# A four-stage vision block on one core: attention steps placed by a table over the start of the pipeline

**Profiler page.** How to read it: one execution, slowest core, us unless ns; L and a number is a source line. 1 busy time by engine, 2 the same in 40 slices (tenths; PEclk the granted TensorE clock), 3 DMA queues, 4 the chain that set the end, 5 groups by cost and what they waited for, 6 DMA issues and landing times. The chain is left out here.

```text
span 1677.8 us, 25769 instructions
## 1 busy us (share of the span) xinstructions
PE 1269.9 (76%) x7988; PEld 594.3 (35%) x7988; DVE 1313.0 (78%) x1719; ACT 1047.0 (62%) x1940; POOL 1106.3 (66%) x1523
## 2 busy tenths in 40 slices
PE   3675768797978778796979787887969696767565
PEld 2442515243433434252524333343425242121212
DVE  2122478898988898998989898988889798979951
ACT  2235566768677676867676777767685767474522
POOL 2013376877767686868687786868686877877740
PEclk9768988899999999898989999998999998676765
DMA  2000569686968686767767687868677687778820
GB/s 69 1 13 7 159 171 258 179 234 176 247 184 228 190 230 193 207 204 188 229 176 234 184 239 195 223 189 220 195 213 203 174 232 205 230 205 234 237 71 7
DMA packets 212961, 303.35 MB, mean 181 GB/s; under 512 B 77196, under 2 KB 77400, under 8 KB 212696
## 3 DMA queue, kind: packets, MB, share of 16 engines
q1 hardware_dynamic: 212824, 301.70, 65.0%
HBM read 274.75 MB, written 20.97 MB: 176 GB/s over the span
## 5 line engine op out<-in xcount | busy, mean ns | idle before, releaser
L1279 POOL TENSOR_TENSOR hc<-hs,c_rep 128x512 f32<-128x512 f32 x512 | 655.3, 1281 | 313.1 <-DVE hs L1062 311.1
L1062 DVE TENSOR_TENSOR_SCAN hs<-bank,state,xd 128x512 f32<-128x512 f32 x512 | 651.6, 1275 | 51.5 <-issue 36.0
L808 ACT ACTIVATE bank<-dl,a_neg 128x512 f32<-128x512 f32 x512 | 350.3, 686 | 165.4 <-DVE hs L1062 118.5
L1053 DVE TENSOR_TENSOR xd<-xd,bank 128x512 f32<-128x512 f32 x512 | 336.5, 662 | 27.6 <-DMA xd<-xdel_rows 22.4
L548 PE MATMUL bank<-q_diag,k_heads 128*128 128x128 f32 x1024 | 189.9, 308 | 10.1 <-ACT shift L801 10.1
L548 PEld LDWEIGHTS bank<-q_diag,k_heads 128*128 128x128 f32 x1024 | 167.1, 198 | 83.1 <-issue 77.5
L538 PE MATMUL bank<-k_heads,q_diag 128*128 128x512 f32 x256 | 160.5, 712 | 40.5 <-ACT pv L801 19.9
L816 ACT ACTIVATE probsT<-bank 128x512 f32<-128x512 f32 x128 | 76.4, 597 | 174.9 <-PE bank L549 174.9
L457 PE MATMUL bank<-hc,wts 128*32 128x512 f32 x1024 | 175.4, 744 | 5.2 <-POOL hc L1279 5.2
L1080 DVE TENSOR_REDUCE neg_max<-bank 128x8 f32<-128x512 f32 x128 | 87.9, 687 | 99.7 <-PE bank L538 99.0
L739 PE MATMUL bank<-e,wts 64*64 64x512 f32 x368 | 63.5, 764 | 78.8 <-ACT e L986 78.8
(11 more groups left out here) (162 smaller groups left out, 2207.0 us busy)
## 6 DMA issues: line engine op xcount, KB each, us to landing
xd<-xdel_rows SPq DMA_DIRECT2D x512, 256.0 KB, 4.5
dl<-delta_rows SPq DMA_DIRECT2D x512, 256.0 KB, 4.1
delta_rows<-delta SPq DMA_DIRECT2D x16, 512.0 KB, 7.6
xdel_rows<-xdel SPq DMA_DIRECT2D x16, 512.0 KB, 5.7
xin<-in_x_dram SPq DMA_DIRECT2D x32, 128.0 KB, 2.6
q_diag<-rot SPq DMA_DIRECT2D x32, 128.0 KB, 2.8
out_dram<-res SPq DMA_DIRECT2D x256, 16.0 KB
k_heads<-rot SPq DMA_DIRECT2D x104, 16.0 KB
```

The costliest lines, as they stand in the source:

```text
L808: act.activation(decay_ps[n % 2][:, :], dl[:, n % 4, :], ACT.Exp, scale=a_neg[:, g:g + 1])\
L1053: dve.tensor_tensor(xd[:, n % 8, :], xd[:, n % 8, :], b_ps[:, :], ALU.mult).then_inc(injected.sem, 1)
L1062: dve.tensor_tensor_scan(hs[:, n % 4, :], decay_ps[n % 2][:, :], xd[:, n % 8, :], state[:, u:u + 1], ALU.mult, ALU.add).then_inc(scanned.s ...
L1279: pool.tensor_tensor(hc[:, n % 8, :], hs[:, n % 4, :], c_rep[:, BAND * h:BAND * h + BAND], ALU.mult)\
```

**Old kernel.**

| what | before |
|---|---|
| median of 3 runs | 1697.93 us (1687.25 to 1699.51) |
| profiled execution, its time | 1679.58 us |
| profiled execution, its span | 1677.8 us |
| PE busy | 1269.9 us, 76% |
| DVE busy | 1313.0 us, 78% |
| ACT busy | 1047.0 us, 62% |
| POOL busy | 1106.3 us, 66% |
| mean DMA rate | 181 GB/s |

**Task.**

```python
h = tok_ref(x)                          # 8x8 windows: qkv, rotary, softmax(q k) v over 8 heads, proj
h = h + mamba(layernorm(h))             # per image, 4096 positions in order
h = h + experts(layernorm(h))           # router, 6 experts of 3 layers, top 2 mixed

# inside tok_ref, per window
attn = softmax(q * scale @ swapaxes(k, -2, -1), axis=-1)
out = (attn @ v) ... @ proj_w.T + proj_b

# inside mamba
xn = x * rsqrt(mean(x * x) + RMS_EPS) * norm_w
x_branch, z = split(xn @ in_proj_w.T, 2)
x_branch = silu(conv1d(x_branch))
delta = softplus(x_branch @ projDelta_w.T + projDelta_b)
h = exp(delta * A) * h + (x_branch * delta) * B_t       # scan over positions, 16 states
y = (sum(h * C_t) + x_branch * D) * silu(z)
out = y @ out_proj_w.T + x
```

**Change tried.** A table now says which attention steps a slot holds; a slot may hold none, one or two. With `t = 32 c + n`: chunk 0's 32 steps begin at `c = -3`, `n = 24` (before: `n = 8`), chunk 1's at `c = -2`, `n = 24` (before: `n = 8`), chunk 2's first eight steps are in the last eight slots ahead of chunk 0's first scan and its other 24 in the first 18 slots of chunk 0's scans (before: 24 steps ahead of the first scan, eight after), and chunk 3's first 24 steps are in the other 14 slots of chunk 0's scans (before: in the last 24 slots of them). From `c = 1` on the order is the old one. The first normalizations of chunks 0 and 1 have their nine parts in consecutive slots, in those of the next attention's steps 0 to 7 and one more (before: spread over slots 8 to 29). Chunk 0's input load is issued ahead of the other setup loads, and the queue's copies of `rot` follow the steps. The work itself is the same.

```diff
@@ -296,7 +296,37 @@
         def attention_at(c, n):
 
 
-            return (c + 3, n - 8) if n >= 8 else (c + 2, n + 24)
+
+            t = SLOTS * c + n
+            if t < -72:
+                return []
+            if t < -40:
+                return [(0, t + 72)]
+            if t < -8:
+                return [(1, t + 40)]
+            if t < 0:
+                return [(2, t + 8)]
+            if t < 18:
+                return [(2, s) for s in range(8 + 4 * t // 3, 8 + 4 * (t + 1) // 3)]
+            if t < SLOTS:
+                return [(3, s) for s in range(12 * (t - 18) // 7, 12 * (t - 17) // 7)]
+            k, s = (c + 3, n - 8) if n >= 8 else (c + 2, n + 24)
+            return [(k, s)] if has(k) else []
+
+        def queries_at(k):
+
+            return {0: (-3, 29), 1: (-2, 29), 2: (-1, 29), 3: (0, 22)}.get(k, (k - 3, 13))
+
+        def normalized_at(c, n):
+
+            if c < 0:
+                if n == 0 and c == -1:
+                    return 0, 8
+                return (c + 2, n - 24) if c > -3 and n >= 24 else (-1, 0)
+            if c == 0 and n < 23:
+                return {0: (1, 8), 18: (2, 0), 19: (2, 1), 20: (2, 2)}.get(n, (-1, 0))
+            part = {8: 0, 9: 1, 10: 2, 23: 3, 25: 4, 26: 5, 27: 6, 28: 7, 29: 8}.get(n)
+            return (-1, 0) if part is None else (c + 2, part)
 
         def run(eng, body):
 
@@ -382,11 +412,12 @@
                     if has(c - 2) and 4 <= n < 8:
                         store(c - 2, 4 * (n - 4), 4 * (n - 3))
                     if has(c + 3):
-                        if n == 4:
+                        if n == 4 and past(c + 2):
                             load(c + 3)
-                        if 12 <= n < 14 and c + 3 >= FIRST_CHUNKS:
-                            heads(c + 3, 4 * (n - 12), 4 * (n - 11))
-                        if n == 13:
+                        at = queries_at(c + 3)[1]
+                        if n in (at - 1, at) and c + 3 >= FIRST_CHUNKS:
+                            heads(c + 3, 4 * (n - at + 1), 4 * (n - at + 2))
+                        if n == at:
                             queries(c + 3)
                     if has(c + 1):
                         if n == 19:
@@ -399,6 +430,7 @@
             bias = COL["rb1"][0]
             sp.dma_start(wts[:, :], packed[:, 0:N_KEPT]).then_inc(loaded, 16)
             sp.dma_start(once[:, 0:N_ONCE], packed[:, N_KEPT:N_KEPT + N_ONCE]).then_inc(loaded, 16)
+            load(0)
             at = SEL["w_sel"][0]
             src = select[0:2 * E, at:at + EP * 128]
             sp.wait_ge(setup_pool, 1)
@@ -756,13 +788,15 @@
                                  (W["wb_5"], c - 2) if has(c - 2) else None)
                 before_weights = (Bk["c0"], c + 1) if has(c + 1) else (G["h2_2"], c - 1)
                 for n in range(SLOTS):
-                    k, s = attention_at(c, n)
+                    steps = attention_at(c, n)
                     if has(c) and n == 14:
                         spread_b(c, odd, 1)
                     if has(c + 1) and n == 30:
                         spread_b(c + 1, 1 - odd, 0)
-                    if has(k):
+                    for k, s in steps:
                         attend_first(k, s)
+                        if (k, s) != steps[-1]:
+                            attend(k, s)
                     if has(c - 2):
                         experts(c - 2, SLOTS + n)
                     if has(c - 1) and n == 1:
@@ -775,7 +809,7 @@
                         experts(c - 1, n)
                     if has(c + 1):
                         prepare(c + 1, 1 - odd, n)
-                    if has(k):
+                    for k, s in steps[-1:]:
                         attend(k, s)
                     if has(c - 1):
                         layers(c - 1, n, before_layers)
...
@@ -1008,29 +1042,34 @@
 
             def body(c, odd):
                 for n in range(SLOTS):
-                    k, s = attention_at(c, n)
+                    steps = attention_at(c, n)
                     far = ahead(c, n, 2)
                     if far:
                         decay(*far)
                     if has(c - 1):
                         layers(c - 1, n)
-                    if has(k):
+                    for k, s in steps:
                         values_out(k, s)
+                        if (k, s) != steps[-1]:
+                            shift_out(k, s)
+                            attend(k, s)
+                            heads(k, s)
                     if has(c):
                         second(c, odd, n)
-                    if has(k):
+                    for k, s in steps[-1:]:
                         shift_out(k, s)
                     if has(c - 1):
                         experts(c - 1, n)
                     if has(c - 2):
                         experts(c - 2, SLOTS + n)
-                    if has(k):
+                    for k, s in steps[-1:]:
                         attend(k, s)
                         heads(k, s)
                     if has(c + 1):
                         prepare(c + 1, 1 - odd, n)
-                    if has(c + 2):
-                        normalize(c + 2, n)
+                    k, r = normalized_at(c, n)
+                    if has(k):
+                        normalize(k, r)
 
             act.wait_ge(loaded, 32)
             act.activation(a_neg[:, :], col("a_log"), ACT.Exp).then_inc(setup_act, 1)
...
@@ -1213,10 +1254,11 @@
                         experts(c - 2, odd, SLOTS + n)
                     if has(c + 1):
                         prepare(c + 1, n)
+                    for k, s in steps[-1:]:
+                        attend(k, s)
+                    k, r = normalized_at(c, n)
                     if has(k):
-                        attend(k, s)
-                    if has(c + 2):
-                        normalize(c + 2, n)
+                        normalize(k, r)
                     if has(c - 1):
                         experts(c - 1, 1 - odd, n)
 
...
@@ -1405,15 +1447,15 @@
 
             def body(c, odd):
                 for n in range(SLOTS):
-                    k, s = attention_at(c, n)
                     if has(c):
                         weigh(c, n)
                     if has(c - 1):
                         experts(c - 1, n)
+                    for k, s in attention_at(c, n):
+                        attend(k, s)
+                    k, r = normalized_at(c, n)
                     if has(k):
-                        attend(k, s)
-                    if has(c + 2):
-                        normalize(c + 2, n)
+                        normalize(k, r)
                     if has(c + 1):
                         prepare(c + 1, 1 - odd, n)
 
```

More of the change, by code:

```diff
@@ L851, in inv_root, with normalize @@
                 act.activation(st[:, to + 1, :], st[:, to, :], ACT.Exp, scale=-0.5).then_inc(mine.sem, 1)
-            def normalize(k, n):
-                if n == 23:
+            def normalize(k, r):
+                if r == 3:
                     act.wait_ge(ln1_pool.sem, ln1_pool.at(k, 2))
                     act.activation(sq[:, :, :], cen[:, :, :], ACT.Square, scale=ROOT).then_inc(ln1_act.sem, 1)
-                if n == 26:
+                if r == 5:
                     act.wait_ge(ln1_dve.sem, ln1_dve.at(k, 2))
                     inv_root(k, st_a, 2, 0, 3, 4, ln1_act, 2)
-                if n == 28:
+                if r == 7:
                     act.wait_ge(ln1_pool.sem, ln1_pool.at(k, 8))
@@ L1108, in attend, with normalize @@
                     dve.reciprocal(rec[:, :, :].unsqueeze(3), pv[:, :, :, HD:HD + 1]).then_inc(rec_ready.sem, 1)
-            def normalize(k, n):
+            def normalize(k, r):
                 st, done = st_a, ln1_dve
-                if n == 8:
+                if r == 0:
                     use = A["proj"]
@@ L1119, in normalize @@
                        .then_inc(use.drained, 1)
-                if n == 9:
+                if r == 1:
                     dve.wait_ge(A["proj"].drained, A["proj"].empty(k))
                     dve.tensor_reduce(st[:, 0, :], hid[:, :, :], X_AXIS, ALU.add).then_inc(done.sem, 1)
-                if n == 25:
+                if r == 4:
                     dve.wait_ge(ln1_act.sem, ln1_act.at(k, 1))
@@ L1301, in attend, with normalize @@
                         .then_inc(att_ready.sem, 1)
-            def normalize(k, n):
-                if n == 10:
+            def normalize(k, r):
+                if r == 2:
                     pool.wait_ge(ln1_dve.sem, ln1_dve.at(k, 1))
                     center(k, hid, st_a, cen, ln1_pool)
-                if n == 27:
+                if r == 6:
                     pool.wait_ge(ln1_act.sem, ln1_act.at(k, 4))
@@ L1313, in normalize @@
                     scale(k, cen, st_a[:, 6, :], lnx, ln1_pool)
-                if n == 29:
+                if r == 8:
                     pool.wait_ge(ln1_act.sem, ln1_act.at(k, 7))
```

**Outcome.** Slower: a run takes 0.61% more time than it did.

The changed kernel took 1702.0 us (median of 12 runs, 1692.67 to 1713.8), the kernel before 1692.97 us (median of 12 runs, 1684.22 to 1699.51) beside it on the same chips. The ratio is 1.0061 with a 95% interval of 1.0031 to 1.0091: slower by about 10 us. Every ratio here is of fast runs alone, and it can differ by up to 0.3% from the quotient of the two medians.

A forecast was written before the change was run, and what follows sets the result against it. The prediction took the way to the first scan, where steps wait on one another, as the bound. A first scan 28 us earlier less 15 us more in chunk 0's scans saves 13 us: 1685 us, range 1667 to 1700.

The forecast's parts named there:

- The way to the first scan, 28 us shorter: Ahead of chunk 0's scans: a net 16 attention steps leave this stretch, so the first scan comes about 28 us earlier.
- 21 us: From chunk 0's projection to its preparation: chunk 1's first eight steps with all the normalization take 21 us; preparation 32 us earlier.
- gave back 6 us: Between chunk 0's preparation and the first scan: 32 denser attention steps, ending with chunk 1's packed normalization, cost 6 us.
- The early load: At the kernel's start: issuing chunk 0's first load earlier may return 2 us.
- Packed normalizations: Ahead of the first scan: chunk 0's sits beside chunk 1's first eight steps, 21 us together; chunk 1's ends the later stretch.
- TensorE's added work, 24 us: In chunk 0's scans: about 6.5 more windows at 3.6 us add 24 us, making 84 us of TensorE alone, without values.
- 99 us for chunk 0's scans, 15 more: Chunk 0's scans, some 84 us before, take 99 us with the moved steps and the waits between steps.
- strongest way to the other side: In chunk 0's scans: paired steps stall in-order engines, about 3.7 us a slot; scans 118 us, kernel 1704 us; no separate chance.
- VectorE has room: In chunk 0's scans: VectorE, busy 65.37 us of some 84 us, can take the moved work.
- Nothing changes from chunk 1's scans on: From chunk 1's scans to the end: no change in time, so no term in the sum.

**Why the prediction was wrong.**

The forecast was 1685 us (1667 to 1700), 13 us faster; measured was a ratio of 1.0061 (1.0031 to 1.0091), about 10 us slower, with a median of 1702.0 us. The main cause: chunk 0's scans, which now hold 48 attention steps instead of 32, took 129.0 us instead of 87.9 us, and this outweighs what the earlier first scan gives. VectorE stood 47.8 us in them (6.6 us before) at row maxima for scores that TensorE had not yet written, with the scans in its queue behind. ScalarE stood 31.6 us (1.6 us before) at the decay, the exponential for a coming scan that needs an earlier scan done, with the attention's exponential behind it that leads to the next scores. So scans wait for scores, and scores for scans. Two changes of order with the same work cut this ring. Taking the scan ahead of the maxima in these 32 slots brought the scans to 113.5 us and the kernel to 0.998 of before (0.9939 to 1.0021); taking ScalarE's decay behind the attention's exponentials instead brought them to 120.7 us and the kernel to 0.9998 (0.996 to 1.0036). Either undoes the loss of the kernel. Neither brings the forecast's gain, and of the 41.1 us by which the scans grew they take back 15.5 and 8.3 us.

**The way to the first scan, 28 us shorter: right in kind, its terms off in size.** The forecast took 16 attention steps out of it. In the two profiles the first scan came 34.0 us earlier. The preparation of chunk 0 opened 15.2 us after chunk 0's projection, where the forecast had 21 us and the kernel before 52.8 us. The stretch behind it took 69.3 us instead of 64.1 us, 5.2 us more where the forecast gave back 6 us. The early load gave 1.65 us (the projection at 76.07 after 77.72 us) for a forecast of 2 us. The stretch varies, though: from chunk 0's projection to the first scan it took 110.6 to 116.9 us in the three profiles with the old table and 84.5 to 93.5 us in the six with the new one, means of 112.9 and 87.0, 26 us apart. With the early load that is about 28 us, so 34.0 us is in part the luck of two profiles.

**Packed normalizations: right that they cost little.** With them and the early load alone the kernel took 1.0005 of before (0.9964 to 1.0046).

**TensorE's added work, 24 us: the number came out, partly by luck.** TensorE was busy 86.45 us in chunk 0's scans, 62.43 before. But its granted clock was 0.76 there and 0.84 before. With the scan taken first, the same matmuls at a clock of 0.85 kept it busy 78.0 us, 15.6 us more than before. The forecast also built its sum for the stretch on this work, 84 us plus waits, and the stretch does not follow it: with three quarters of the transposed scores of chunks 2 and 3 left out the scans took 132.4 us (one execution, at a clock of 0.66), with their main matmuls doubled 127.8 us (at 0.85).

**99 us for chunk 0's scans, 15 more: this step failed.** It measured 129.0 us, 41.1 more. (The forecast started from a window of 84 us; the scans of before took 87.9.) It added TensorE's busy time and a guess for waits, and did not ask in which order VectorE and ScalarE take what the new steps bring. The forecast named such an event as its strongest way to the other side, paired steps that stall the in-order engines, with 118 us for the scans and 1704 us for the kernel. The median was 1702.0 us, but the agreement is partly luck, as the scans took 129.0 us. The event was given too little weight, and the kernel before could have told: in its order scores lead their maxima by two slots and VectorE waits for them only 6.6 us, and two steps in a slot use that lead up.

**"VectorE has room": true and of no use.** It was busy 73.32 of 129.0 us. Room on an engine helps only if what stands at the head of its queue can run.

**Nothing changes from chunk 1's scans on: right within what can be seen.** Chunk 1 starts 7.1 us later in the changed profile. The rest up to the last scan took 6.3 us more, and that stretch spreads from 1334.2 to 1351.2 us over the ten profiles.

**What else was a candidate.** TensorE's granted clock in these scans fell from 0.84 to 0.76. With the transposed scores computed twice it was 0.85 and the scans took 127.8 us, so the clock is not the cause of the 41 us; the added matmuls may hide some 4 us of what it gave back. Chunk 3's queries came late by DMA and cost one stand of 10.8 us; with the DMA earlier and the keys spread by the engines the scans took 124.1 us and the kernel still 1.0053 of before (0.9996 to 1.011).

**What stays open.** With the scan first the scans still take 113.5 us, 25.6 us more than before. VectorE then still stands 29.9 us at the maxima, and no run cut the ring at both links. A second candidate is the attention itself, as each window's steps wait on one another. Where there is nothing to scan, the changed kernel's maxima follow 4.06 us apart while TensorE is at its fast level, and in the kernel with the doubled transposed scores, which is still at the slow level at that time, 6.59 us apart (two successive maxima of chunk 0 in each):

```profile
54.08 0.69 DVE L1119 TENSOR_REDUCE neg_max<-bank 128x8 f32<-128x512 f32 x1 [3.37 <-PE bank L570]
58.14 0.69 DVE L1119 TENSOR_REDUCE neg_max<-bank 128x8 f32<-128x512 f32 x1 [3.37 <-PE bank L570]
```

```profile
56.37 0.69 DVE L1120 TENSOR_REDUCE neg_max<-bank 128x8 f32<-128x512 f32 x1 [5.89 <-PE bank L570]
62.96 0.69 DVE L1120 TENSOR_REDUCE neg_max<-bank 128x8 f32<-128x512 f32 x1 [5.89 <-PE bank L570]
```

The maxima of two windows lie two steps apart, so by an estimate from the first pair 48 steps take 24 x 4.06 = 97 us without a single scan, more than the 87.9 us of before and nearly the whole of the forecast's 99 us. The forecast had no term for it, and no run tells how much of the 25.6 us it is. Open, too, is why half of the move, with 16 of chunk 2's steps instead of 8 ahead of the first scan, came out at 1.0125. Its profile has the lowest granted clock on the way to the first scan, 0.61, but what held the clock down there was not isolated.

**What to carry to other kernels.**

When work is moved out of a start-up phase into a phase that seems to have room, look at each engine's queue in the new phase and ask what now stands ahead of the instruction that sets the pace, and how many slots its producer is ahead of it. A software pipeline's lead is counted in slots: where a slot holds two steps, a lead of two slots becomes one. Where the pace-setting instruction can go first in its slot, put it first, and check every engine for the second half of the ring. And price the moved work by its own chain of waits as well as by busy time: here a window of the attention took 4.06 us with nothing to scan beside it.

**What the runs showed of the hardware.**

TensorE reached its fast level at different times in executions of the same instructions. In the changed kernel's profile a pair of score matmuls took 1.12 us at 48.85 us, in that of the kernel with the doubled transposed scores, whose order is the same up to there, 2.07 us at 47.67 us (timelines of the two):

```profile
48.85 1.12 PE L570 MATMUL bank<-k_heads,q_diag 128*128 128x512 f32 x2 [0.33 <-ACT pv L835]
```

```profile
47.67 2.07 PE L570 MATMUL bank<-k_heads,q_diag 128*128 128x512 f32 x2 [0.33 <-ACT pv L836]
```

Chunk 0's projection reached VectorE at 76.07 us in the one and at 90.52 us in the other, 14.5 us apart with nothing changed ahead of it. (The latter's profiled execution took 1717.0 us, 14 us above its median of 1703.0 us.) The clock column does not show it: both windows read 1.00, and only the matmuls' number and times tell them apart (windows of TensorE alone, the changed kernel first).

```profile
40.00:60.00 20.00, 14.99 (x148) 1.00 0.00 1
```

```profile
40.00:60.00 20.00, 16.96 (x99) 1.00 0.00 1
```

Behind that point the clock column does tell. From chunk 0's projection to the first scan the same order took 84.5 us at a granted clock of 0.78, 90.2 us at 0.67 and 93.5 us at 0.64. So a single profile says little on a difference of 10 us ahead of the first scan, and the medians decide. The Trainium skill states under "TensorE: Matmul & The Clock Gate", section "What's actually happening", that the clock has two levels only, and that the number of matmuls which run at the slow one at the start differs between runs of one kernel. The traces agree with both. Of the 128 such pairs in the changed kernel 108 took 1.0 to 1.2 us and 10 took 2.0 or 2.1 us; 10 lay between, as the pair of 1.85 us at 195.46 us. And the start differs by 14.5 us, 0.9% of the kernel.
